# Sort and experts of a mixture-of-experts layer in one block; earlier signal for the first expert's weights; earlier addition of the last attention rows

## The edit

`dispatch` and `experts` become one function, `moe`, with one block. Each engine goes from its part of the sort straight to its part of the expert tiles. SyncE passes on expert 0's weights before it waits for the gathered rows and asks for experts 1 to 3. GpSimd asks for the addition of the last batch's attention rows to `out` once the router's extra columns are saved, ahead of the first gathers. Since all buffers now exist at once, the sort's three PSUM results take parts of the expert tiles' banks, and its large tables lie in the last slot of the weight ring. The loops over the tiles, their instructions and their waits are the same; the two zero fills of `h` stand ahead of the sort on VectorE.

```diff
@@ -94,8 +94,8 @@
-        dispatch(nc, dispf_d, disph_d, load_expert, logits, idg, ids, first, second, eoff, eneed, ecum, extra, xg, x_in, x2_saved, row_dram, out)
-        experts(nc, load_expert, we, gu_in, dn_in, ident, idg, ids, first, second, eoff, eneed, ecum, xg, x_in, last_acc, hid_added, row_dram, out)
+        moe(nc, dispf_d, disph_d, load_expert, we, gu_in, dn_in, ident, logits, idg, ids, first, second, eoff, eneed, ecum, extra, xg, x_in, last_acc,
+            x2_saved, hid_added, row_dram, out)
...
+def moe(nc, dispf_d, disph_d, load_expert, we, gu_in, dn_in, ident, logits, idg, ids, first, second, eoff, eneed, ecum, extra, xg, x_in, last_acc,
+        x2_saved, hid_added, row_dram, out):
...
+        pos, tot, rps = gu[0][0][:, 0:E * NT], gu[0][1][:, 0:E], htr[:, 0:2 * NTP]
...
         sl, hi = sb("sl", [P, JT]), sb("hi", [P, JT])
         hib, lob = sb("hib", [P, JT], BF16), sb("lob", [P, JT], BF16)
-        oh, iotas = sb("oh", [P, P, JT], BF16), sb("iotas", [P, P, JT], BF16)
-        same = sb("same", [P, NTP, JT], BF16)
-        rhs = sb("rhs", [P, 2, NTP, JT], BF16)
+        spare = we[:, (RING_WE - 1) * 2 * ECOLS:RING_WE * 2 * ECOLS].bitcast(BF16)
+        oh, iotas = (spare[:, i * P * JT:(i + 1) * P * JT].rearrange("p (q n) -> p q n", n=JT) for i in range(2))
...
+            def landed(e, down):
+                sp.wait_ge((dn_in if down else gu_in)[e % RING_WE], 32 * (e // RING_WE + 1))
+                sp.sem_inc(dn_ready if down else gu_ready, 1)
...
             load_expert(sp, 0, False)
             load_expert(sp, 0, True)
             sp.wait_ge(pad_saved, 16)
+            sp.sem_inc(up_done, 1)
+            sp.sem_inc(down_done, 1)
+            landed(0, False)
+            landed(0, True)
+            for i in range(NG):
+                sp.wait_ge(x_in[i], 16)
+            for e in range(1, RING_WE):
+                load_expert(sp, e, False)
+                load_expert(sp, e, True)
+            for e in range(1, RING_WE):
+                landed(e, False)
+                landed(e, True)
+            for e in range(RING_WE, E):
+                tiles = sp.value_load(ecum[0:1, e - RING_WE:e - RING_WE + 1], min_val=1, max_val=NTILE + 1)
+                sp.wait_ge(up_done, tiles)
+                load_expert(sp, e, False)
+                landed(e, False)
+                sp.wait_ge(down_done, tiles)
+                load_expert(sp, e, True)
+                landed(e, True)
 
         @block.gpsimd
         def _(pool):
+            def gather(i):
+                pool.wait_ge(xtr_done, i - NG + 1)
+                pool.wait_ge(h_ready, i - NG + 1)
+                pool.wait_ge(ws_ready, i - NG + 1)
+                pool.indirect_dma_start(xg[i % NG][:, :], None, row_dram, bass.IndirectOffsetOnAxis(ap=idg[:, i:i + 1], axis=0)).then_inc(x_in[i % NG], 16)
+
             nc.gpsimd.memset(zrow[:, :], 0.0).then_inc(zeroed, 1)
             nc.gpsimd.memset(onesb[:, :], 1.0).then_inc(consts, 1)
             nc.gpsimd.memset(one8[:, :], 1.0).then_inc(consts, 1)
             pool.wait_ge(consts, 2)
             pool.wait_ge(extra_saved, 16)
             pool.wait_ge(x2_saved, 16 * B)
+            pool.dma_start(out[(B - 1) * S:B * S, :].rearrange("(t p) d -> p t d", p=P), last_acc[:, :, :], accum_op=ALU.add).then_inc(hid_added, 16)
             pool.wait_ge(sources, 1)
             for i in range(NG):
                 pool.indirect_dma_start(xg[i][:, :], None, row_dram, bass.IndirectOffsetOnAxis(ap=idg[:, i:i + 1], axis=0)).then_inc(x_in[i], 16)
+            pool.wait_ge(hid_added, 16 * B)
+            for i in range(NTILE):
+                pool.wait_ge(y_ready, i + 1)
+                if i:
+                    pool.wait_ge(y_out, 16 * i)
+                pool.indirect_dma_start(out, bass.IndirectOffsetOnAxis(ap=ids[:, i:i + 1], axis=0), y[i % 3][:, :], None,
+                                        compute_op=ALU.add).then_inc(y_out, 16)
+                if i + NG < NTILE:
+                    gather(i + NG)
...
+            pe.wait_ge(consts, 2)
+            pe.wait_ge(h_in, 16)
+            pe.wait_ge(counted, 1)
+            nc.tensor.matmul(tot, onesb[:, :], incl[:, :].rearrange("p (e t) -> p e t", t=NT)[:, :, NT - 1], start=True, stop=True)
+            nc.tensor.matmul(pos, trib, chT[:, :], start=True, stop=False)
+            nc.tensor.matmul(pos, onesb[:, :], excl[:, :], start=False, stop=True).then_inc(placed, 1)
+            for n in range(JT):
+                pe.wait_ge(onehots, 1 if n < NT else 2)
+                last = nc.tensor.matmul(rps, oh[:, :, n], rhs[:, :, :, n], start=(n == 0), stop=(n == JT - 1))
+            last.then_inc(inverted, 1)
+            transposes(0)
...
```

More of the change, by code:

```diff
@@ L1564 @@
 DISPF_COLS = 2 * E * NT + 2 + NTP
 DISPH_COLS = 2 * P + 2 * NT + NTP * 2 * NT
-def experts(nc, load_expert, we, gu_in, dn_in, ident, idg, ids, first, second, eoff, eneed, ecum, xg, x_in, last_acc, hid_added, row_dram, out):
+def moe(nc, dispf_d, disph_d, load_expert, we, gu_in, dn_in, ident, logits, idg, ids, first, second, eoff, eneed, ecum, extra, xg, x_in, last_acc,
+        x2_saved, hid_added, row_dram, out):
     with ExitStack() as ctx:
@@ L1592, in experts @@
         half_ready, ws_ready = sem("half_ready"), sem("ws_ready")
-        block = ctx.enter_context(nc.Block())
+        pos, tot, rps = gu[0][0][:, 0:E * NT], gu[0][1][:, 0:E], htr[:, 0:2 * NTP]
+        JT = 2 * NT
+        dispf, disph = sb("dispf", [P, DISPF_COLS]), sb("disph", [P, DISPH_COLS // 2])
+        onesb = sb("onesb", [P, P], BF16)
+        top, den = sb("rtop", [P, NT]), sb("den", [P, NT])
+        best, key = [sb(f"best{c}", [P, NT]) for c in range(2)], sb("key", [P, NT])
+        prob, rest, eq = sb("rprob", [P, NT, E]), sb("rest", [P, NT, E]), sb("eq", [P, NT, E])
@@ new lines, in moe @@
+        c1, c2 = sb("c1", [P, NT, E]), sb("c2", [P, NT, E])
+        chT, incl, excl = sb("chT", [P, E * NT], BF16), sb("incl", [P, E * NT], BF16), sb("excl", [P, E * NT], BF16)
+        nt, cum, base, one8 = sb("nt", [P, E]), sb("cum", [P, E]), sb("tbase", [P, E]), sb("one8", [P, E])
+        slot = sb("slot", [P, E * NT])
+        sl, hi = sb("sl", [P, JT]), sb("hi", [P, JT])
+        hib, lob = sb("hib", [P, JT], BF16), sb("lob", [P, JT], BF16)
+        spare = we[:, (RING_WE - 1) * 2 * ECOLS:RING_WE * 2 * ECOLS].bitcast(BF16)
@@ new lines, in moe @@
+        oh, iotas = (spare[:, i * P * JT:(i + 1) * P * JT].rearrange("p (q n) -> p q n", n=JT) for i in range(2))
+        same = spare[:, 2 * P * JT:2 * P * JT + NTP * JT].rearrange("p (i n) -> p i n", n=JT)
+        rhs = spare[:, 3 * P * JT:3 * P * JT + 2 * NTP * JT].rearrange("p (v i n) -> p v i n", i=NTP, n=JT)
+        zrow = sb("zrow", [P, D])
+        res = sb("res", [P, 2, NTP])
+        tmp, wrap = sb("tmp40", [P, NTP]), sb("wrap40", [P, NTP])
+        ge = sb("ge", [P, NTP, E])
+        zeroed, pad_saved, extra_saved = sem("zeroed"), sem("pad_saved"), sem("extra_saved")
@@ new lines, in moe @@
+        f_in, h_in, own_sem, shifted, exped = sem("dispf_in"), sem("disph_in"), sem("down_own"), sem("shifted"), sem("exped")
+        spread, sources = sem("spread"), sem("sources")
+        consts, counted, placed, weighed, onehots, inverted = (sem(n) for n in ("dconsts", "counted", "placed", "weighed", "onehots", "dinverted"))
+        block = ctx.enter_context(nc.Block())
+        at = 2 * E * NT
+        reset_f, order = dispf[:, 0:E * NT], dispf[:, E * NT:at].rearrange("p (t e) -> p t e", e=E)
@@ L1595, in _ @@
+        pidx, pad_row, tile_no = dispf[:, at:at + 1], dispf[:, at + 1:at + 2], dispf[:, at + 2:at + 2 + NTP]
+        table = disph[:, :].bitcast(BF16)
+        trib, iotab, code, i40b = table[:, 0:P], table[:, P:2 * P], table[:, 2 * P:2 * P + JT], table[:, 2 * P + JT:2 * P + JT + NTP * JT]
         @block.sync
@@ L1599, in landed @@
                 sp.sem_inc(dn_ready if down else gu_ready, 1)
+            sp.dma_start(dispf[:, :], dispf_d).then_inc(f_in, 16)
+            sp.dma_start(disph[:, :], disph_d).then_inc(h_in, 16)
+            sp.wait_ge(zeroed, 1)
+            sp.dma_start(out[B * S:B * S + P, :], zrow[:, :]).then_inc(pad_saved, 16)
+            load_expert(sp, 0, False)
+            load_expert(sp, 0, True)
+            sp.wait_ge(pad_saved, 16)
             sp.sem_inc(up_done, 1)
             sp.sem_inc(down_done, 1)
+            landed(0, False)
+            landed(0, True)
             for i in range(NG):
@@ L1607, in _ @@
                 load_expert(sp, e, True)
-            for e in range(RING_WE):
+            for e in range(1, RING_WE):
                 landed(e, False)
@@ L1626, in gather @@
                 pool.indirect_dma_start(xg[i % NG][:, :], None, row_dram, bass.IndirectOffsetOnAxis(ap=idg[:, i:i + 1], axis=0)).then_inc(x_in[i % NG], 16)
+            nc.gpsimd.memset(zrow[:, :], 0.0).then_inc(zeroed, 1)
+            nc.gpsimd.memset(onesb[:, :], 1.0).then_inc(consts, 1)
+            nc.gpsimd.memset(one8[:, :], 1.0).then_inc(consts, 1)
```

(90 more changed lines are left out.)

155 lines of the change are left out of this document (removed).

## What the kernel has to compute

```python
    hidden = hidden + attn @ o_w.T
    h2 = rmsnorm(hidden, ffn_norm_w)
    tok = h2.reshape(T, D)                                  # T = 2048, D = 512
    probs = jax.nn.softmax(tok @ gate_w.T, axis=-1)         # E = 8
    topv, topi = jax.lax.top_k(probs, TOP_K)                # TOP_K = 2
    topw = topv / (jnp.sum(topv, axis=-1, keepdims=True) + 1e-09)
    combine = jnp.zeros((T, E), tok.dtype).at[jnp.arange(T)[:, None], topi].set(topw)
    eg = jnp.einsum('td,eid->eti', tok, wg)                 # I = 352
    eu = jnp.einsum('td,eid->eti', tok, wu)
    eo = jnp.einsum('eti,edi->etd', jax.nn.silu(eg) * eu, wd)
    moe_out = jnp.einsum('te,etd->td', combine, eo).reshape(B, S, D)
    return hidden + moe_out
...
    x = x + _L0_ffn_ref(_layernorm(x, axis=-1), ...)
```

## Where the time went without the edit

| | |
|---|---|
| median of 3 runs | 1465.03 us (1464.09 to 1466.55) |
| profiled execution, span | 1464.1 us |
| busy PE / DVE / ACT / POOL | 1268.7 / 838.2 / 719.6 / 383.0 us |
| save of the router's extra columns to `row_scratch` (ACT), asked for at | 1124.32 us |
| busy PE, 1120 to 1140 us, granted clock 0.50 | 5.39 us |
| busy PE, 1140 to 1160 us, granted clock 0.50 | 1.08 us |
| busy PE, 1160 to 1180 us, granted clock 0.80 | 15.66 us |
| busy PE, 1180 to 1200 us, granted clock 1.00 | 18.57 us |
| busy PE, 1200 to 1250 us, granted clock 1.00 | 48.09 us |

### Its profile

The page is one execution under the profiler, slowest core; times in us unless marked ns, Lnnn a source line. Parts: engine busy times, 40 slices in busy tenths (PEclk is TensorE's granted clock), DMA queues, the critical chain, the costliest instruction groups (busy, mean ns, idle before and its releaser), DMA issues. The chain is left out here.

```text
span 1464.1 us, 22579 instructions
## 1 busy us (share of the span) xinstructions
PE 1268.7 (87%) x6845; PEld 1022.3 (70%) x6845; DVE 838.2 (57%) x2459; ACT 719.6 (49%) x2289; POOL 383.0 (26%) x545
## 2 busy tenths in 40 slices
PE   1867899999999989889999999989885299999995
PEld 0455676787776778677767778778664288888995
DVE  7667877666876657578757656565535022222321
ACT  6447755556675555466645655546542022222331
POOL 0223221332322223133213133223210123334332
PEclk9889999999999999999999999999997599999998
DMA  3270324350535465547535565764214786774443
GB/s 94 79 266 22 135 109 178 135 200 9 219 101 201 150 217 177 195 140 207 176 130 196 178 215 179 200 201 148 87 58 174 244 293 189 214 234 75 83 76 43
DMA packets 89444, 227.85 MB, mean 156 GB/s; under 512 B 12080, under 2 KB 49840, under 8 KB 79088
## 3 DMA queue, kind: packets, MB, share of 16 engines
q1 hardware_dynamic: 75552, 201.21, 39.2%
q0 software_dynamic: 10848, 24.71, 9.1%
q10 hardware_dynamic: 2928, 0.49, 0.2%
HBM read 146.65 MB, written 79.72 MB: 155 GB/s over the span
## 5 line engine op out<-in xcount | busy, mean ns | idle before, releaser
L527 POOL TENSOR_TENSOR prob<-prob,rtotal 128x128 f32<-128x128 f32 (+2 forms) x192 | 116.9, 614 | 459.1 <-DVE rtotal L1270 439.7
L1264 DVE TENSOR_SCALAR_CACHE_REDUCE prob<-bank,nscale 128x128 f32<-128x128 f32 (+3 forms) x256 | 135.0, 545 | 166.7 <-PE bank L705 166.3
L944 ACT ACTIVATE prob<-prob,bias 128x128 f32<-128x128 f32 (+3 forms) x256 | 144.8, 566 | 154.3 <-DVE prob L1264 153.5
L669 PE MATMUL bank<-w_hi,hT_hi 128*128 128x512 f32 x480 | 175.1, 365 | 15.0 <-DVE rot L1229 14.9
L724 PE MATMUL bank<-pT,v 128*128 128x512 f32 (+3 forms) x512 | 175.0, 444 | 9.7 <-ACT pT L950 9.1
L950 ACT ACTIVATE pT<-bank 128x512 f32<-128x512 f32 (+3 forms) x256 | 103.8, 433 | 140.6 <-PE bank L713 140.0
L1657 PE MATMUL gu<-we,xT_hi 128*128 x624 | 155.8, 332 | 17.0 <-SPq L1599 14.3
L669 PE MATMUL bank<-w_hi,hT_lo 128*128 128x512 f32 x480 | 163.7, 341 | 0.0
L669 PE MATMUL bank<-w_lo,hT_hi 128*128 128x512 f32 x480 | 163.6, 341 | 0.0
L504 POOL TENSOR_TENSOR r<-r,rot 128x640 f32<-128x640 f32 x60 | 99.9, 1666 | 189.8 <-DVE rot L1229 189.8
L1657 PEld LDWEIGHTS gu<-we,xT_hi 128*128 128x128 f32 x624 | 109.0, 190 | 23.4 <-issue 21.4
(11 more groups left out here) (291 smaller groups left out, 2854.5 us busy)
## 6 DMA issues: line engine op xcount, KB each, us to landing
w_hi<-ws_scratch SPq DMA_DIRECT2D x24, 1024.0 KB, 5.0
w_lo<-ws_scratch SPq DMA_DIRECT2D x24, 1024.0 KB, 7.3
we<-wx_scratch SPq DMA_DIRECT2D x16, 1408.0 KB, 12.0
we<-wx_scratch SPq DMA_DIRECT2D x16, 768.0 KB, 10.0
stage<-in_wexp SPq DMA_DIRECT2D x64, 176.0 KB, 2.3
wx_scratch<-ehi SPq DMA_DIRECT2D x64, 176.0 KB, 2.6
wx_scratch<-stage SPq DMA_DIRECT2D x64, 176.0 KB, 2.6
stage<-in_wqkvo SPq DMA_DIRECT2D x40, 256.0 KB, 3.4
```

Source lines behind the costliest of these rows:

```text
L527: nc.gpsimd.tensor_tensor(p, p, rtotal[:, 4 * h + q:4 * h + q + 1].broadcast_to([P, KEYS[q]]), ALU.mult).then_inc(prob_ready, 1)
L669: last = nc.tensor.matmul(o, hT[a][:, k, t * P:(t + 1) * P], wkv(j, c, k) if kv else wq(j, c, k), start=(k == 0 and n == 0), stop=(k == KC ...
L944: nc.scalar.activation(p, p, ACT.Exp, bias=bias[:, 4 * h + q:4 * h + q + 1], scale=-1.0, accum_out=total[:, 4 * h + q:4 * h + q + 1]).then ...
L1264: nc.vector.tensor_scalar(prob[(G * it + h) % (LAG + 1)][:, P_AT[q]:P_AT[q] + KEYS[q]], bank[SC + q % 2][:, 0:KEYS[q]], nscale[it % 2][:, ...
```

## Measured

Run time stayed within half a per cent, down by 0.46%.

| | before | after |
|---|---|---|
| median | 1465.01 us (6 runs, 1463.42 to 1466.55) | 1457.57 us (6 runs, 1454.59 to 1459.97) |
| ratio | | 0.9954, 95% interval 0.9932 to 0.9976 |
| profiled execution, span | 1464.1 us | 1458.1 us |

The change makes the kernel 7.4 us faster by the medians, where 12 had been forecast. Measured once more, beside 23 runs of the kernel before, it was 8.7 us faster, ratio 0.9940 (0.9918 to 0.9961). The ratios are those of the measurement as recorded; they differ a little from the quotients of the medians (0.9949 in the table's case).

What follows compares the result with a forecast made beforehand. Between attention and expert tiles TensorE was taken to be waiting, on the late weight signal and gathered rows; later stages stay unchanged. 14 - 2 = 12 us, so 1465 - 12 = 1453 us, between 1446 and 1460.

Steps and rivals of the forecast that it cites:

- 14 us won at the first tile: First expert product: both waits ahead of it removed, start expected between 12 and 17 us earlier, 14 us taken.
- 2 given back: First scatter-adds among the loads of experts 1 to 3: 2 us of delay may pass on to the chain.
- the stated range: Whole kernel: between 1446 and 1460 us, around 1453 us; chance 0.92 for faster by over 0.2%.
- The start of the tiles: Between attention and expert tiles: first product 12 to 17 us earlier than 1162.58, depending on gathers and early addition.
- The two cases of the forecast: At the gathers: queued behind the addition, first product near 1150.5, 12 us earlier; passing it, near 1145, 17 us earlier.
- the middle of 14: First product: something between the 12 and 17 us of earlier start, taken as 14 us.
- The loads: Loads of experts 1 to 3: still begin about 1147, run to about 1178; early addition takes 1 MB out, helping them.
- what the scatter-adds give back: Start of expert tiles: first two scatter-adds fall inside the loads and follow one another; 2 us may pass on.
- the forecast's own figures: Scatter-adds: one that met load traffic took 9.21 us, where the median is 4.9.
- the 2 that should pass on: Scatter-add chain: of the delay from meeting the loads, 2 us may reach the chain.

## Afterwards

### Why the forecast was right in direction and too large

The kernel got 7.4 us faster, where 12 had been forecast from 14 us won at the first tile less 2 given back. The time fell into the stated range.

**Main cause of the gain: the signal for expert 0's weights.** It stood behind twelve requests on SyncE and came at 1162.5 us, while TensorE was ready for the first product near 1150. With that signal alone moved ahead, in the two blocks of the kernel before, the time fell from 1463.67 to 1459.19 us, by 4.5 us, ratio 0.9956 (0.9939 to 0.9973). The whole change has 7.4 us, 0.9954 (0.9932 to 0.9976), and measured once more 8.7 us, 0.9940 (0.9918 to 0.9961). The signal is thus more than half of the gain by any of these numbers; the intervals overlap, so what the other two parts of the change add together is not resolved.

**The start of the tiles: right, and each part has its number.** It had been said that the first product would come 12 us earlier if the gathers queue behind the early addition and 17 if they pass it. Counted from the request that saves the last attention rows, the last one ahead of the sort, it came at 50.5 us before, at 37.8 with the signal alone, at 33.3 with one block and the addition left behind the gathers, and at 37.1 and 37.8 with the whole change. So the signal wins 12.7 us, the removed block boundary 4.5 more, and the addition ahead of the gathers takes 3.8 to 4.5 back: the first gather took 3.6 us without it in front, and 7.0 and 7.2 with it. The two cases of the forecast were the two kernels; the start won 13.4 and 12.7 us where the middle of 14 had been taken. The gathers do wait for the addition: it landed at 1143.6, the first of them at 1144.2.

**The loads: longer than forecast, and helped as forecast.** The loads of experts 1 to 3 had been put down as running until about 1178. No run shows that: from the first request at 1147.35 to the last landing they took 43.0 us before, until 1190.4, and 38.6 us with the change, until 1184.9. That the early addition takes 1 MB out of this crowd, and helps the loads, was right.

**The step that failed: what the scatter-adds give back.** Where 2 us had been forecast, 9.2 came in one profile and 6.4 in another: the 39 tiles took 286.7 and 283.9 us from the first tile's first product to the last tile's, against 277.5 before. In both, 7.5 us were lost by tile 8. The reasoning named the right thing, that the first two scatter-adds would fall among the loads of experts 1 to 3. But two that take 9.21 us instead of 4.9 make 8.6 us by the forecast's own figures, or 4.3 less the one that was slowed before already, and it gave no sum for the 2 that should pass on. Besides, three things were missing. First, a third scatter-add was slowed: they took 11.0, 8.8 and 9.0 us, where before one of the first three was slowed, to 9.2. The third left at 1185.8, when the loads of experts 1 to 3 had landed, and met the load of expert 4, asked for at 1187.1. Over the first five the sum is 42.0 us against 36.1 before. Second, the gathers asked for behind them were slowed as well, to 11.6 us for tile 4's rows and 9.8 for tile 6's, and it is those that TensorE waits for: 11.7 us of waits for gathered rows after the first tile, against 6.1. Third, TensorE, once idle, came back at half clock. The windows of the kernel after (us, then busy time and count on PE, PEld, DVE, ACT, POOL, granted clock, DMA share, GB/s) show it:

```profile
1174.00:1178.00 4.00, 0.27 (x2) 0.00 (x0) 0.58 (x1) 0.55 (x1) 1.59 (x1) 1.00 1.01 416
1178.00:1182.00 4.00, 3.66 (x12) 2.89 (x13) 0.69 (x1) 0.60 (x1) 0.98 (x1) 0.70 1.01 379
1184.00:1188.00 4.00, 4.00 (x27) 3.90 (x26) 1.07 (x4) 0.88 (x2) 1.87 (x2) 1.00 0.08 13
1194.00:1198.00 4.00, 0.49 (x3) 0.43 (x3) 0.58 (x1) 0.55 (x1) 2.05 (x2) 0.83 1.05 393
1198.00:1202.00 4.00, 4.00 (x12) 3.10 (x11) 0.69 (x1) 0.60 (x1) 0.51 (x1) 0.50 0.63 131
```

TensorE has almost nothing to do from 1174 to 1178 and from 1194 to 1198, with the DMA engines full; between the two, from 1184 to 1188, one burst of loads is over and the next has hardly begun. Behind the second gap the clock is 0.50, the lower level of 1.2 GHz, and the nine down products of a tile, which take 2.34 us elsewhere from the first's start to the last's end, took 4.20 us there. Behind the first they took 3.75. The Trainium skill, "TensorE: Matmul & The Clock Gate", Part 1, has this as a gate that passes fewer pulses after the array was idle; the trace agrees.

**That it begins with the loads of experts 1 to 3 is shown from two sides.** With them left out (their weights replaced by a constant, the number of products unchanged) the tiles took 275.7 us, the first three scatter-adds took 4.8, 4.7 and 5.0 us, and all of an earlier start of 10.1 us was still there at the last tile; the kernel took 1449.46 us, the median of two runs. The load of expert 4 was asked for at the same moment there, at 1187.1, but met the fourth scatter-add, and tile 6 started without a wait: from tile 5 to tile 9 it took 29.6 us, 30.3 before and 33.9 with the change. By these profiles that load costs more when the chain is already late. With two of the three moved ahead, into the sort, and the third landed before the first scatter-add left, the tiles took 271.9 us, although the kernel as a whole lost (1467.44 us), since 24 KB that release the gathers then took 31.4 us. Before the change these three loads, asked for from 1147 us on, ran while TensorE waited for its signal and worked on its first tiles; the first scatter-add left only at 1180 and was the only one of the first three to be slowed. Starting the tiles earlier put the second one and the gathers behind both among them, and the third into the next load. Holding two of the loads back over more tiles did not keep the gain (1459.44 us): early tiles kept most of theirs, and the later loads crowded instead. So load traffic beside the scatter-adds costs, in one burst or spread.

The Trainium skill, "DMA: Bandwidth & Descriptors", "Issuing engines are not separate DMA queues", says that transfers of all issuing engines run on the same 16 DMA engines and interleave there. The trace agrees: with the weight loads in flight on SyncE's queue, GpSimd's scatter-adds went on, in 8.8 to 11.0 us instead of 4.9.

**Left open.** Whether the kernel with one block, the early signal and the addition behind the gathers is truly faster than the change whole: it took 1454.99 us in four runs, ratio 0.9932 (0.9907 to 0.9958), an interval that overlaps those of the whole change and of the signal alone. How the 6.4 to 9.2 us divide between the waits for rows and the lower clock was not measured apart; in the trace the nine down products behind the two gaps take 3.3 us longer than at full clock. Why the two profiles of one kernel differ by 2.8 us behind tile 8 is open. The kernel before without the loads of experts 1 to 3 was not tried, so what these loads cost it is not known.

### What to carry to other kernels

When a wait is taken away, ask what else ran under it: the bulk loads that it covered will now overlap the small transfers of the stage that starts earlier. Charge each transfer in a chain that is one-at-a-time at its slowed time (here 9 to 11 us instead of 5), and the gathers behind it too; and look at which load the chain meets next, once it is late. A signal that one engine relays should stand ahead of that engine's own bulk requests, and a transfer that nothing needs yet should stand behind the one that starts the next stage. Here the second won 3.8 to 4.5 us at the start of the stage; in the total it is not settled.

### What the runs showed of the hardware

- A 24 KB save of 12-byte pieces took 6.5 us when it was asked for after the load of expert 0 had landed, 10.6 us beside that load, and 31.4 us beside the loads of three experts, where it landed 1.0 us behind the last of them.
- Two executions of one kernel spread over 5 us and more here (1454.59 to 1459.97 for the kernel after, 1450.24 to 1465.99 when measured once more), and the unchanged part ahead of the sort alone differed by 4 us between profiles (1109.47 to 1113.50). Comparing stages from a common event was needed to see differences of 4 us.
- Gaps of 3.9 and 3.5 us on TensorE were followed by a granted clock of 0.70 and 0.50 in the next 4 us, in the middle of a stage that is at full clock in nearly all its other stretches.
- While GpSimd filled two slots of the weight ring (14.6 us), a VectorE instruction on 128x16 elements took 6.60 us and ended with the fill; it takes 0.17 us without it.
